# The row maxima of attention: the mask added by TensorE, and one VectorE reduction per unit

### Which function is being tuned?

```python
x = x + 0.5 * ffn(layernorm(x))          # top-1 group of 4, both experts of it
x = x + attn(layernorm(x))
x = x + 0.5 * ffn(layernorm(x))

def attn(x):
    q, k, v = x @ Wq.T + bq, x @ Wk.T + bk, x @ Wv.T + bv      # (32, 256, 16, 8)
    scores = einsum('bqhd,bkhd->bhqk', q, k) * attn_scale
    scores = where(mask, -inf, scores)   # causal in chunks of 64
    return einsum('bhqk,bkhd->bqhd', softmax(scores), v) @ Wo.T + bo
```

### Which lines change?

The mask of the maxima becomes a bf16 tile that holds the 128x128 mask four times, and GpSimd makes the copies at the start. TensorE opens each unit of the maxima with a product of the bf16 identity and the mask (256 columns where the unit has two heads, 512 where it has four), and the query-by-key products accumulate on it in the same bank. VectorE takes the maxima of a unit with one reduction over the bank, viewed as heads by keys, in place of one masked reduction per head (two or four). The buffers, the waits and the order of the units are as before.

```diff
-        mask_qk = sb("mask_qk", [P, 2 * P])
+        mask_qk = sb("mask_qk", [P, 4 * P], BF16)
...
-            for k in range(1, 4):
-                step(g.tensor_copy(mask_kq[:, k * P:(k + 1) * P], mask_kq[:, 0:P]))
+            for m in (mask_qk, mask_kq):
+                for k in range(1, 4):
+                    step(g.tensor_copy(m[:, k * P:(k + 1) * P], m[:, 0:P]))
...
                     heads, q, keys = (range(h + 2 * k, h + 2 * k + 2), 0, SEQ) if k < 2 else (range(h, h + 4), 1, P)
-                    for j, head in enumerate(heads):
-                        ins = v_.tensor_tensor_reduce(src[:, j * keys:(j + 1) * keys], src[:, j * keys:(j + 1) * keys],
-                                                      mask_qk[:, 0:keys], 1.0, LEAST, ALU.add, ALU.max,
-                                                      maxs[:, q, head:head + 1])
-                    ins.then_inc(max_free, 1)
+                    v_.tensor_reduce(maxs[:, q, heads.start:heads.stop], src[:, :].rearrange("p (h k) -> p h k", k=keys),
+                                     AX_X, ALU.max).then_inc(max_free, 1)
...
                 if k < 2:
+                    both = dst[:, :].rearrange("p (h k) -> p h k", h=2)
+                    t_.matmul(both[:, :, 0:P], identb[:, :], mask_qk[:, 0:2 * P].rearrange("p (h k) -> p h k", h=2),
+                              start=True, stop=False, skip_group_check=True)
                     for j in range(2):
                         h = 4 * g + 2 * k + j
-                        ins = t_.matmul(dst[:, j * SEQ:(j + 1) * SEQ], q_stack[r][0:KMAX, u, h, 0:P],
-                                        k_stack[r][0:KMAX, u, h, :], start=True, stop=True)
+                        ins = t_.matmul(both[:, j, :], q_stack[r][0:KMAX, u, h, 0:P], k_stack[r][0:KMAX, u, h, :],
+                                        start=False, stop=(j == 1), skip_group_check=True)
                 else:
+                    t_.matmul(dst[:, :], identb[:, :], mask_qk[:, :], start=True, stop=False, skip_group_check=True)
                     for j in range(4):
                         h = 4 * g + j
                         ins = t_.matmul(dst[:, j * P:(j + 1) * P], q_stack[r][0:KMAX, u, h, P:SEQ],
-                                        k_stack[r][0:KMAX, u, h, P:SEQ], start=True, stop=True)
+                                        k_stack[r][0:KMAX, u, h, P:SEQ], start=False, stop=(j == 3),
+                                        skip_group_check=True)
                 ins.then_inc(max_full, 1)
```

More of the change, by code:

```diff
@@ L44 @@
 BIG = -1e30
-LEAST = -3e38
 PAIRS = BATCH // 2
```

### What does the profiler show before the change?

The page is one execution under the profiler, slowest core; times in us unless marked ns, Lnnn a source line. Parts: engine busy times, 40 slices in busy tenths (PEclk is TensorE's granted clock), DMA queues, the critical chain, the costliest instruction groups (busy, mean ns, idle before and its releaser), DMA issues.

```text
span 1163.7 us, 28359 instructions
## 1 busy us (share of the span) xinstructions
PE 963.3 (83%) x8156; PEld 726.3 (62%) x8221; DVE 855.6 (74%) x4056; ACT 511.2 (44%) x1089; POOL 487.9 (42%) x554
## 2 busy tenths in 40 slices
PE   2823899999955699999999999999984379999996
PEld 2821677788842366666666666666652157778785
DVE  7988566676645689899998888998855945556563
ACT  1223233333321166666666666666662323333332
POOL 8134666666623233222222233332000466666662
PEclk9999999999985599999999999999996579999998
DMA  8005111111137233333333333333200611111110
GB/s 264 0 22 127 38 44 41 41 45 40 39 81 201 64 119 101 105 111 110 110 110 110 108 107 101 104 103 98 82 2 0 150 38 41 40 39 44 40 42 15
DMA packets 77360, 89.54 MB, mean 77 GB/s; under 512 B 9148, under 2 KB 68164, under 8 KB 72288
## 3 DMA queue, kind: packets, MB, share of 16 engines
q1 hardware_dynamic: 68576, 71.46, 21.7%
q0 software_dynamic: 8704, 17.13, 5.5%
HBM read 58.88 MB, written 30.22 MB: 77 GB/s over the span
## 4 chain that ended last, share of the span: by engine, by line
PE 59%; DVE 29%; issue 5%; DMA 2%; ACT 2%; SPq 1%; DVEq 0%; POOL 0%; POOLq 0%; ACTq 0%
DVE bank L1075 13%; PE bank L1300 11%; PE bank L1254 6%; PE bank L1256 5%; PE bank L1255 5%; PE bank L1265 5%; PE bank L1392 4%; DVE maxs L1075 3%; PE bank L1349 3%; PE bank L1324 2%; DVE prob L955 2%; PE bank L1368 2%; PE bank L1375 2%; PE bank L1206 2%; PE bank L1395 2%
## 5 line engine op out<-in xcount | busy, mean ns | idle before, releaser
L1075 DVE CUSTOM_DVE_ANT_0 bank<-bank,mask_qk 128x256 f32<-128x256 f32 (+1 forms) x1024 | 330.6, 393 | 60.7 <-PE bank L1349 40.6
L768 ACT ACTIVATE prob<-bank 128x512 f32<-128x512 f32 x384 | 223.2, 598 | 71.6 <-PE bank L1368 53.0
L1041 DVE SCALAR_TENSOR_TENSOR ffn_space<-ffn_space,prob,bank 128x256 f32<-128x256 f32 x272 | 118.7, 478 | 150.0 <-ACT ffn_space L698 145.9
L694 ACT COPY ffn_space<-bank 128x256 f32<-128x256 f32 x272 | 88.1, 376 | 258.3 <-PE bank L1265 258.3
L565 POOL DMA_INDIRECT prob<-token_rows,ids x136 | 138.9, 1021 | 45.6 <-issue 40.1
L1300 PE MATMUL bank<-down_s,ffn_space 128*128 x1088 | 152.0, 283 | 1.4 <-ACT ffn_space L694 1.3
L1075 DVE DVE_READ_ACCUMULATOR2_ANT maxs<- 128x1 f32 x1024 | 146.4, 143 | 0.0
L1300 PEld LDWEIGHTS bank<-down_s,ffn_space 128*128 128x128 f32 x1088 | 131.9, 191 | 16.0 <-issue 8.4
L1349 PE MATMUL bank<-k_stack,q_stack 96*128 96x256 bf16 x512 | 97.7, 284 | 10.1 <-DMA k_stack<-qk_parts 6.1
L1368 PE MATMUL bank<-q_stack,k_stack 98*128 98x256 bf16 x512 | 98.6, 274 | 0.0
L698 ACT ACTIVATE ffn_space<-bank 128x512 f32<-128x512 f32 x136 | 83.5, 614 | 29.9 <-PE bank L1256 29.9
(11 more groups left out here) (189 smaller groups left out, 2030.0 us busy)
## 6 DMA issues: line engine op xcount, KB each, us to landing
q_stack<-qk_parts SPq DMA_DIRECT2D x96, 192.0 KB
k_stack<-qk_parts SPq DMA_DIRECT2D x96, 192.0 KB
qk_parts<-ffn_space SPq DMA_DIRECT2D x32, 384.0 KB, 5.0
token_rows<-rows SPq DMA_DIRECT2D x16, 528.0 KB, 8.4
rows<-x SPq DMA_DIRECT2D x8, 520.0 KB, 7.2
rows<-in_x SPq DMA_DIRECT2D x8, 512.0 KB, 7.2
prob<-token_rows,ids POOLq DMA_INDIRECT x136, 2.6
x<-norm_space,ids POOLq DMA_INDIRECT x68, 2.3
```

What stands on the lines that cost most here:

```text
L694: s_.copy(hidT[:, 1 - w, cols], HT[1 - w][:, cols]).then_inc(f_hTs, 1)
L768: s_.activation(dst, src[:, :], ACT.Exp).then_inc(st_free, 1)
L1041: ins = v_.scalar_tensor_tensor(hid[:, w, h], silu[:, w, h], slot_rows[:, u, W0 + e:W0 + e + 1], UP[w][:, h], ALU.mult, ALU.mult)
L1075: ins = v_.tensor_tensor_reduce(src[:, j * keys:(j + 1) * keys], src[:, j * keys:(j + 1) * keys], mask_qk[:, 0:keys], 1.0, LEAST, ALU.add, ...
```

### What were the times without the change?

| | |
|---|---|
| time, median of 3 runs (lowest to highest) | 1165.12 us (1164.40 to 1165.92) |
| the profiled execution: its time / its span | 1165.59 us / 1163.7 us |
| TensorE (PE) busy, whole span | 963.3 us (83%) |
| VectorE (DVE) busy, whole span | 855.6 us (74%) |
| ScalarE (ACT) busy, whole span | 511.2 us (44%) |
| from 630 to 730 us, in the attention loop: PE / DVE / ACT busy | 95.10 / 90.06 / 65.20 us of 100.00, granted clock 1.00 |
| chain of waits, whole span: maxima (L1075) on VectorE | 13% (bank) + 3% (maxs) |
| pieces of the chain that belong to a pair's own products: L1329, L1319, L1324, L1324 | 1.09, 0.44, 1.06, 0.91 us |

### What was predicted before the run?

TensorE and VectorE were both taken as nearly full in the loop: 16.2 + 12.7 + 3.5 = 32.4 us per two batches (31.9 without small waits) against 30.4, 22 to 30 us over fifteen pairs, less some 3: 1185 us (1165 to 1200).

### Did it help?

The kernel now needs 0.96% more time.

The changed kernel takes 1175.66 us (median of four runs, 1175.28 to 1176.86), against 1164.76 us for the kernel before in the same comparison: a ratio of 1.0096, with a 95% interval of 1.0084 to 1.0109, so 10.9 us more.

A forecast was written before the change was run, and what follows sets the result against it.

The forecast's parts named there:

- the sign: Whole kernel: slower, by about 20 us, with chances of 0.80 slower, 0.08 the same and 0.12 faster.
- TensorE's products: Attention loop: twelve added identity products per batch cost TensorE 1.76 us, 3.5 us in two batches.
- The price of a product: On TensorE: 256 columns more make a product 0.38 - 0.27 = 0.11 us longer.
- how much of the loop was TensorE's own work: Attention loop: TensorE needs 16.2 and about 12.7 us of two batches' 30.4; VectorE costs about 1.5 us.
- the heavier batch: Second of two loop batches, also carrying a pair's projections: 16.2 us, on TensorE from end to end.
- the lighter one: First of two loop batches: takes 14.2 us, hangs on VectorE's maxima late; TensorE would need about 12.7 us.
- small waits: In the heavier batch: perhaps 0.5 us, which makes two batches 31.9 us if they go.
- The count of pairs: Attention loop: 1.5 to 2.0 us worse per two batches, over fifteen pairs 22 to 30 us.
- The gain ahead of the loop: The 24 units ahead of the loop, where VectorE paces, give back some 3 us.
- VectorE's part: A unit's two instructions, 0.38 us apart, become one of 0.65 us, freeing some 2 us per batch.
- The other side: Heavier batch hides 2 to 3 us of waiting for maxima banks: about 1155 us; chance of faster 0.12.

### Why the sign was right and the size too large

The prediction was 1185 us (1165 to 1200), the result 1175.66. Its chances were 0.80 for slower and 0.08 for the same. The direction came true; but with a limit of 2% for the same time the result counts as the same, as 1185 us, 1.7% up, would have. Times below are against the kernel before as it ran in the same comparison.

- **The main cause: TensorE's products.** The identity products are 1.76 us per batch on the engine that already set the pace. Shown by taking them out and by doubling them: the changed kernel without them, and so without the mask in the maxima, took 1136.37 us (29.4 us under the kernel before, where the changed kernel is 10.9 us above it), and with each made twice, two batches took 35.12 us in place of 31.66, 3.46 us for products priced at 3.52.
- **The price of a product** was read from how much longer a product of 512 columns is than one of 256, 0.11 us. That was right: in the changed kernel the product of 256 columns starts 0.11 us before the next one, that of 512 columns 0.22 us. The Trainium skill, in "TensorE: Matmul & The Clock Gate", section "Back-to-back issue gap", counts 262 and 518 cycles at 2.4 GHz for a single product of these sizes, which is 0.109 and 0.216 us by our estimate; the trace agrees, at a granted clock of 1.00. The same section gives 131 ns as the sustained spacing at 512 columns; here the products of 512 columns hold the engine for 0.22 us, and the measurement decides.
- **The step that failed: how much of the loop was TensorE's own work.** The prediction took the heavier batch of each two, 16.2 us, as TensorE's work from end to end, since the chain of waits stays on TensorE there; it got 12.7 us for the lighter one from that, and so put 1.5 us per two batches on waits for VectorE, plus perhaps 0.5 of small waits. TensorE needs less: 17.46 - 1.76 = 15.70 us for the heavier batch, which took 16.33, and 14.20 - 1.76 = 12.44 for the lighter, which took 14.10. So 0.63 and 1.66 us were waits, 2.29 in all. With VectorE relieved and no products, two batches took 28.69 us in place of 30.43, so 1.74 us were for VectorE, near the 1.5; the other 0.55 stayed, and the trace names score banks that ScalarE empties for most of it (4.2 us in 420 us of the kernel before, 4.0 there). The products fill both kinds: in the changed kernel 0.4 us of the latter is left in the same 420 us, and two batches take 31.66 us, not 31.9 to 32.4. The chain follows one engine to its end and skips the short waits inside, and matmul records overlap: TensorE showed 95.10 us of 100.00 busy, while 2.29 of 30.43 us, 7.5%, were waits. The Trainium skill says in "Perfetto Trace Analysis", section "Identifying the Most-Contended Engine", that matmul busy time is not a good measure of how close to its limit a kernel is; the trace agrees, with 4.9% idle beside 7.5% of waits.
- **The count of pairs.** The loop was forecast to grow by 22 to 30 us, fifteen times what two batches lose. It grew by 16.3: two batches lose 1.23 us (31.66 less 30.43), and the last four batches (58.64 us before, 58.96 now), whose stretch carries no projections of queries and keys, lost only 0.3 us together.
- **The terms outside the loop.** The gain ahead of the loop was put at some 3 us, and was 5.0. TensorE's granted clock differed there too (0.50 from 380 to 400 us in the kernel before, 0.76 in the changed one). But with VectorE relieved and no products it was 0.50 again, and the maxima of the third batch were still done 6.9 us earlier (their copy at 407.94 against 414.82 us), so the gain is not the clock's. Another 1.5 us came after the last batch's maxima, which the sum left out; its cause was not isolated. With the loop's 16.3 us that makes the 9.8 us between the spans. The prediction's own terms give 19 to 27 us, of which it took about 20.
- **VectorE's part.** The reduction over a unit was estimated at 0.65 us; its record is 0.685 us long on the mean, with some 0.6 from one start to the next (two in 1.28 us), and VectorE's busy share in the loop fell from 90% to 69%. The relief is real: alone, with no products and no mask in the maxima, it is worth 29.4 us. With the products in place it is worth half of that, as the product kernel with VectorE's old instructions put back shows: it took 1191.35 us, 25.6 us above the kernel before, where the changed kernel is 10.9 above it. Most of VectorE's waits then vanish under the products: two batches took 32.23 us there, 0.57 more than in the changed kernel, where VectorE's waits of before were 1.74.
- **The other side**, that the heavier batch hid 2 to 3 us of waits and the kernel would come to about 1155 us, did not happen: it hid 0.63 us. The idea behind it was right in kind, and is a part of why the loss was smaller than forecast.

The four kernels side by side, each less the kernel before in its own comparison:

| | VectorE as before | one reduction per unit |
|---|---|---|
| no identity product | 0 (kernel before) | -29.4 us |
| identity product | +25.6 us | +10.9 us (the change) |

The products cost 25.6 us on a slow VectorE and 40.3 us on a fast one; the relief gives 29.4 us without them and 14.7 with them. At 1.76 us for each of some 30 batches they would be 53 us. Of the 13 us between 40.3 and 53, 8 are the 0.55 us per two batches of waits that the products fill, over 14.5 times two batches. The trace without the products, its longest execution, has 5.6 us more in the two batches around the longest waits for the keys, with the granted clock at 0.50 behind them. How much of this the other executions have was not isolated.

### What carries over to other kernels?

Where two engines are both near full, price a shift of work by how long each holds up the other per round, not by busy shares: the change here took 2.29 us of waits out of a round (1.74 of them for VectorE) and put 3.52 us of work into it. Work moved onto the engine that already sets the pace cost its full duration here, and only the waits that it filled were free. And the waits inside a stretch are found by adding up the spacing of its instructions, since overlapping records and a chain that stays on one engine hide them.

### What did the runs show that was not expected?

With each product made twice, TensorE paused four times, 75 us apart, each time where the loop over four batches returns to its start. The chain of that kernel from 535 to 562:

```profile
540.07 0.22 PE bank L1400 x8
540.29 2.98 issue
543.26 1.08 PE bank L1397 x8
544.35 0.43 PE bank L1400 x8
544.77 0.33 issue
545.11 0.63 PE bank L1355
```

Its windows view over the pause and behind it (stretch, length, busy us, and at the end the granted clock, DMA share and GB/s):

```profile
540.00:543.00 3.00, 0.29 (x12) 0.02 (x3) 0.95 (x3) 0.00 (x0) 0.53 (x1) 1.00 0.16 30
544.00:546.00 2.00, 1.67 (x18) 0.95 (x12) 0.00 (x0) 0.59 (x1) 1.01 (x4) 0.50 0.54 156
```

The instruction queue in the page of that kernel and then of the changed one (packets, MB, share):

```profile
q8 instruction: 75, 1.23, 0.4%
```

```profile
q8 instruction: 37, 0.61, 0.2%
```

For 2.98 us TensorE waited for nothing that the profile names. Behind the pause its granted clock fell from 1.00 to 0.50 (from 2.4 to 1.2 GHz), so the products ran at half their pace (0.43 us against 0.22 for the same line), and the batch took 4.8 us more in all. Four such pauses are 19 of the 19.5 us that the products do not explain. The queue that loads instructions moved 75 packets in place of 37. From 540 to 780 us, inside the loop, the DMA view has 30 packets of it for this kernel and none for the changed one, so the longer loop has a part of its program loaded again on each pass. That these loads cause the pause is argued from the place and the counts, and was not tried by itself.
